# Queue order and operand scales in a fused GRU and RK4 recurrence

### What is the reference?

```python
# layer 1: GRU over 64 steps, x: (64, 64, 512), W_hh: (512, 1536)
gi = x @ W_ih + b_ih
gh = h @ W_hh + b_hh
r = sigmoid(i_r + h_r); z = sigmoid(i_z + h_z)
n = tanh(i_n + r * h_n)
h = (1.0 - z) * n + z * h              # output x + h
# layer 2: RK4 step of a coupled oscillator, its drive is x + h of layer 1
def _derivative(q, p, drive, coupling, bias):
    i_couple = jnp.tanh(q) @ coupling.T     # coupling: (512, 512)
    dq = q - q ** 3 / 3.0 - p + drive + i_couple + bias
    dp = EPSILON * (q + ALPHA - BETA * p)
    return (dq, dp)
q_next = q + DT / 6.0 * (dq1 + 2 * dq2 + 2 * dq3 + dq4)
p_next = p + DT / 6.0 * (dp1 + 2 * dp2 + 2 * dp3 + dp4)
q_next = jnp.clip(q_next, -CLAMP, CLAMP)
p_next = jnp.clip(p_next, -CLAMP, CLAMP)    # output adds q_next
```

### Which lines change?

The order of instructions in the queues of ScalarE, VectorE and GpSimd is changed. The high and low parts of h and of W_hh now carry one common scale each (2^6 and 2^8) in place of a low part scaled by 2^11 beside an unscaled high part; the splits of h and W_hh become one `scalar_tensor_tensor` each in place of a `tensor_tensor_reduce`, and the sums of the gates multiply by the joint scale. No buffer, no matmul and no transfer is added or removed.

```diff
...
+
+WHH_SCALE = 2.0 ** 8
+H_SCALE = 2.0 ** 6
+GATE_JOIN = 1 / (WHH_SCALE * H_SCALE)
...
                 act.wait_ge(h_ready, u) if u else act.wait_ge(cond_loaded, 16)
-                nc.scalar.activation(h16[:, :, HI], by_block(h[:, :]), ACT.Copy, scale=-1.0).then_inc(h_hi_ready, 1)
+                nc.scalar.activation(h16[:, :, HI], by_block(h[:, :]), ACT.Copy, scale=H_SCALE).then_inc(h_hi_ready, 1)
...
-            def old_b(t):
+            def new_b_drift(t):
...
                 times(b_drift[:, :], b[:, :], -HALF / BETA, b_drift_ready)
-                times(b_kept[:, :], b[:, :], B_KEPT, b_kept_ready)
...
             times(q_raw[:, :], h[:, :], UNIT, q_loaded)
-            old_b(0)
+            new_b_drift(0)
             act.wait_ge(gi_bias_ready, 2)
...
                 act.wait_ge(whh_loaded[i], 16)
-                split_hi(half_of(whh_hi, i), half_of(whh_raw, i), whh_hi_ready)
+                split_hi(half_of(whh_hi, i), half_of(whh_raw, i), whh_hi_ready, WHH_SCALE)
                 for g in range(2 * i, 2 * i + 2) if i < K + 2 else ():
...
                     hidden_hi(u)
+                    times(b_kept[:, :], b[:, :], B_KEPT, b_kept_ready)
                 if t > 0:
...
                 stage_begins(t, 1)
-                if u < T:
-                    gate_tanh(u, r_tanh, r_sum, r_sum_ready, r_ready, 0.5)
                 act.wait_ge(y_ready[1], t + 1)
...
                 times(q_third[:, 0, :], q_step_e[:, :], 1.0 / 3, q_third_ready)
+                if u < T:
+                    gate_tanh(u, r_tanh, r_sum, r_sum_ready, r_ready, 0.5)
                 for c, k in half_x_block_of(t):
...
                     gate_tanh(u, n_gate, n_sum, n_sum_ready, n_ready, 1.0)
+                    new_b_drift(u)
                     gate_tanh(u, z_tanh, z_sum, z_sum_ready, z_ready, 0.5)
-                    old_b(u)
             act.wait_ge(clip_ready, T)
...
                 dve.wait_ge(h_hi_ready, u + 1)
-                split_lo(h16[:, :, LO], by_block(h[:, :]), h16[:, :, HI]).then_inc(h_lo_ready, 1)
-
-            def gate_low(u, summed, ps, low_part, low_done, add, join=JOIN):
+                fma(h16[:, :, LO], by_block(h[:, :]), H_SCALE, h16[:, :, HI], h_lo_ready, ALU.subtract)
+
+            def gate_low(u, summed, ps, low_part, low_done, add, join=GATE_JOIN):
...
                 dve.wait_ge(low_done, u + 1)
-                tt(by_block(total[:, :]), sums(ps, K, HI), by_block(low_part[:, :]), ALU.add, done)
+                fma(by_block(total[:, :]), sums(ps, K, HI), GATE_JOIN, by_block(low_part[:, :]), done)
...
             def gate_n_low(u):
-                gate_low(u, n_done, ps_n, n_low, n_low_ready, by_block(n_bias[:, :]), JOIN / 2)
+                gate_low(u, n_done, ps_n, n_low, n_low_ready, by_block(n_bias[:, :]), GATE_JOIN / 2)
...
                 dve.wait_ge(n_low_ready, u + 1)
-                fma(by_block(n_hidden[:, :]), sums(ps_n, K, HI), 0.5, by_block(n_low[:, :]), n_hidden_ready)
+                fma(by_block(n_hidden[:, :]), sums(ps_n, K, HI), GATE_JOIN / 2, by_block(n_low[:, :]), n_hidden_ready)
...
+                if t:
+                    dve.wait_ge(clip_ready, t)
                 dve.wait_ge(e_ready, t + 1)
...
-
-            def tanh_parts(t, s, between):
-                tanh_hi(t, s, 0)
-                tanh_hi(t, s, 1)
-                between()
-                tanh_lo(t, s, 0)
-                tanh_lo(t, s, 1)
...
                 dve.wait_ge(whh_hi_ready, i + 1)
-                split_lo(half_of(whh_lo, i), half_of(whh_raw, i), half_of(whh_hi, i)).then_inc(whh_lo_ready, 1)
+                fma(half_of(whh_lo, i), half_of(whh_raw, i), WHH_SCALE, half_of(whh_hi, i), whh_lo_ready, ALU.subtract)
                 for g in range(2 * i, 2 * i + 2) if i < K + 2 else ():
                     store_gi(g)
-            tanh_parts(0, 0, lambda: cube(0))
+            tanh_hi(0, 0, 0)
+            tanh_hi(0, 0, 1)
+            tanh_lo(0, 0, 0)
+            tanh_lo(0, 0, 1)
+            cube(0)
             def split_coupling(k):
...
                 if t > 0:
-                    tanh_parts(t, 0, lambda: clip_q(t))
+                    tanh_hi(t, 0, 0)
                 drive(t)
                 if t > 0:
+                    tanh_hi(t, 0, 1)
+                    clip_q(t)
+                    tanh_lo(t, 0, 0)
+                    tanh_lo(t, 0, 1)
+                own_e(t)
+                if t > 0:
                     cube(t)
-                own_e(t)
                 if u < T:
...
-                tanh_parts(t, 1, lambda: stage_given(t, 1))
+                tanh_hi(t, 1, 0)
+                tanh_hi(t, 1, 1)
+                stage_given(t, 1)
+                tanh_lo(t, 1, 0)
+                tanh_lo(t, 1, 1)
                 stage_part(t, 1)
...
-                tanh_parts(t, 2, lambda: stage_given(t, 2))
+                tanh_hi(t, 2, 0)
+                tanh_hi(t, 2, 1)
+                stage_given(t, 2)
+                tanh_lo(t, 2, 0)
+                tanh_lo(t, 2, 1)
                 stage_part(t, 2)
...
-                tanh_parts(t, 3, lambda: end_b(t) if u < T else None)
+                tanh_hi(t, 3, 0)
+                if u < T:
+                    end_b(t)
+                tanh_hi(t, 3, 1)
+                stage_given(t, 3)
+                tanh_lo(t, 3, 0)
+                tanh_lo(t, 3, 1)
+                if u < T:
+                    gate_z_low(u)
                 stage_part(t, 3)
-                stage_given(t, 3)
-                if u < T:
-                    gate_z_low(u)
+                if u < T:
+                    gate_z_sum(u)
                 stage_rest(t, 3)
-                if u < T:
-                    gate_z_sum(u)
                 stage_end(t, 3, 0)
...
                 subtract(q_step[:, :], q[:, 1, :], q[:, 0, :], q_step_ready)
-                stage_b(t, 2)
                 pool.wait_ge(q_step_ready, t + 1)
                 add(q_step_e[:, :], q_step[:, :], e[:, :], q_step_e_ready)
+                stage_b(t, 2)
                 if t > 0:
...
                     gate_n_sum(u)
-                    h_less_n(u)
                     pool.wait_ge(b_raw_ready, t + 1)
                     nc.gpsimd.tensor_scalar(b[:, :], b_raw[:, :], B_MIN * UNIT, B_MAX * UNIT, op0=ALU.max, op1=ALU.min).then_inc(b_ready, 1)
+                    h_less_n(u)
                     drive_base(u)
...
```

More of the change, by code:

```diff
@@ L786, in _ @@
                 stage_end(t, 2, 1)
-                tanh_parts(t, 3, lambda: end_b(t) if u < T else None)
-                stage_part(t, 3)
+                tanh_hi(t, 3, 0)
+                if u < T:
+                    end_b(t)
+                tanh_hi(t, 3, 1)
                 stage_given(t, 3)
+                tanh_lo(t, 3, 0)
+                tanh_lo(t, 3, 1)
                 if u < T:
                     gate_z_low(u)
-                stage_rest(t, 3)
+                stage_part(t, 3)
                 if u < T:
                     gate_z_sum(u)
+                stage_rest(t, 3)
                 stage_end(t, 3, 0)
```

### What does the profiler show before the change?

How to read it: one execution, slowest core, us unless ns; L and a number is a source line. 1 busy time by engine, 2 the same in 40 slices (tenths; PEclk the granted TensorE clock), 3 DMA queues, 4 the chain that set the end, 5 groups by cost and what they waited for, 6 DMA issues and landing times.

```text
span 544.1 us, 37283 instructions; the slowest of 8 cores (543.0 to 544.5 us)
## 1 busy us (share of the span) xinstructions
PE 432.9 (80%) x14720; PEld 405.6 (75%) x14720; DVE 431.4 (79%) x3322; ACT 283.2 (52%) x1760; POOL 291.0 (53%) x1220
## 2 busy tenths in 40 slices
PE   2557788888887788888887888888888787878785
PEld 1547778787877777878787787887877787777774
DVE  3788878778877877887787787788888878887886
ACT  4755555555545555554554555555454545554553
POOL 0125555555555555555565555555555565555654
PEclk9859998999988999899998989899999989898998
DMA  8930000000000000000000000000000000000000
GB/s 213 286 123 5 4 9 5 11 4 5 10 4 10 4 9 5 4 9 7 9 4 10 4 5 10 4 9 5 9 6 5 10 4 10 4 9 5 10 4 8
DMA packets 6511, 11.85 MB, mean 22 GB/s; under 512 B 1216, under 2 KB 3264, under 8 KB 6336
## 3 DMA queue, kind: packets, MB, share of 16 engines
q1 hardware_dynamic: 6336, 9.47, 6.1%
HBM read 8.42 MB, written 1.05 MB: 17 GB/s over the span
## 4 chain that ended last, share of the span: by engine, by line
DVE 29%; POOL 26%; issue 20%; ACT 10%; PE 9%; SPq 3%; DMA 3%; POOLq 0%; DVEq 0%
PE ps_chain L302 9%; POOL given_base L807 6%; POOL y L810 6%; DVE th L631 6%; POOL b_next L807 5%; DVE q L672 4%; ACT ps_th L457 3%; POOL b_sum L807 3%; ACT z_tanh L448 3%; ACT q_third L469 3%; DMA cpl_raw<-cpl_in 3%; POOL q_step_e L807 3%; DVE ps_chain L546 2%; POOL q_step L810 2%; DVE z_part L550 2%
## 5 line engine op out<-in xcount | busy, mean ns | idle before, releaser
L302 PE MATMUL ps_chain<-th,cpl_lo 128*128 128x32 f16 x4096 | 144.8, 178 | 89.9 <-DVE th L631 82.2
L302 PEld LDWEIGHTS ps_chain<-th,cpl_lo 128*128 128x128 f16 x4096 | 120.5, 96 | 113.6 <-DVE th L631 109.3
L302 PE MATMUL ps_chain<-th,cpl_hi 128*128 128x40 f16 x4096 | 145.0, 181 | 0.0
L631 DVE TENSOR_SCALAR th<-ps_th 128x16 f16<-128x16 f32 x512 | 80.0, 173 | 76.4 <-ACT ps_th L457 61.7
L302 PEld LDWEIGHTS ps_chain<-th,cpl_hi 128*128 128x128 f16 x4096 | 123.2, 97 | 0.0
L457 ACT ACTIVATE ps_th<-q 128x16 f32<-128x16 f32 x384 | 60.8, 179 | 75.5 <-DVE q L672 73.2
L672 DVE TENSOR_REDUCE q<-ps_chain 128x16 f32<-128x48 f32 x384 | 69.1, 204 | 14.0 <-PE ps_chain L302 2.2
L289 PE MATMUL ps_rz<-h,whh_lo 128*128 128x32 f16 x2032 | 71.6, 177 | 6.1 <-DVE gi L553 4.9
L289 PE MATMUL ps_rz<-h,whh_hi 128*128 128x40 f16 x2032 | 72.1, 180 | 0.0
L807 POOL TENSOR_TENSOR b_next<-b,y_kappa 128x32 f32<-128x32 f32 x128 | 32.1, 251 | 66.2 <-ACT y_kappa L469 66.0
L289 PEld LDWEIGHTS ps_rz<-h,whh_lo 128*128 128x128 f16 x2032 | 61.1, 96 | 6.5 <-issue 5.1
(11 more groups left out here) (95 smaller groups left out, 971.7 us busy)
## 6 DMA issues: line engine op xcount, KB each, us to landing
wih_raw<-wih_in SPq DMA_DIRECT2D x8, 384.0 KB, 9.6
whh_raw<-whh_in SPq DMA_DIRECT2D x8, 384.0 KB, 12.6
x<-x_in SPq DMA_DIRECT2D x4, 256.0 KB, 13.9
cpl_raw<-cpl_in SPq DMA_DIRECT2D x4, 256.0 KB, 14.2
out<-x SPq DMA_DIRECT2D x16, 64.0 KB, 1.6
h<-cond_in SPq DMA_DIRECT2D x1, 16.0 KB, 10.4
bih<-bih_in SPq DMA_DIRECT2D x1, 6.0 KB, 9.4
bhh<-bhh_in SPq DMA_DIRECT2D x1, 6.0 KB, 9.0
```

Of the source, the lines that this page charges most:

```text
L302: mm = nc.tensor.matmul(th_sums(out_half)[:, groups, i * B:(i + 1) * B], weights[:, k, m * P:(m + 1) * P], th16[:, k, moving].rearrange("p ...
L631: nc.vector.tensor_scalar(th16[:, blocks(a), TH_HI], by_block(ps_th[a][:, 0:HB]), TH_SCALE[s], None, op0=ALU.mult).then_inc(th_hi_ready[a], 1)
```

### What were the times without the change?

| | before |
|---|---|
| median of 3 runs | 546.91 us (546.82 to 547.9) |
| the profiled execution's own time | 546.64 us |
| its span, slowest core | 544.1 us (cores: 543.0 to 544.5) |
| PE / PEld busy | 432.9 / 405.6 us (80% / 75%) |
| DVE busy | 431.4 us (79%) |
| ACT / POOL busy | 283.2 / 291.0 us (52% / 53%) |
| chain that ended last, by engine | DVE 29%; POOL 26%; issue 20%; ACT 10%; PE 9% |

### What happened to the run time?

Run time went down by 12.6%.

The changed kernel takes 478.17 us (median of 4 runs, 477.79 to 478.51) against 546.87 us before (546.46 to 547.9, 4 runs): ratio 0.8741, 95% interval 0.8726 to 0.8756, faster by 68.7 us. That is 1.07 us for each of the 64 time steps.

The account below looks back on a forecast made before the run. Bound by a loop of waits repeated 64 times, 7.89 us a step. Savings of 0.8, 0.25 and 0.1 sum to 1.15 us a step; 1.05 taken, times 64, is 67 us, so 480 us, between 469 and 497.

Parts of the forecast that it names:

- The wait between stages 1 and 2: GpSimd waits 1.07 us for y_kappa behind r_tanh; reordering shrinks stage 1 from 2.55 to about 1.75 us, 0.8 a step.
- The reason given for 1.75 us: Stage 2's tanh, at 303.67 before, can start as soon as r_tanh and the reduction allow, near 302.75.
- The end of stage 3: z_sum ahead of the last sum and early b_drift start z_tanh some 0.3 us sooner; reduction no longer waits: 0.25 us.
- The fused split of h: The fused split of h saves VectorE another 0.1 us a step.
- Stage 0: In the first stage clip, own_e and cube stand later than before, one reason to take 1.05 of 1.15 us a step.
- VectorE's load: VectorE would be busy for about 6.3 us of a 6.8 us step, so not all of the saving arrives.
- The strongest way to the other side: Denser TensorE work gets a lower clock; at 0.75 throughout, 8.13 us busy a step, some 562 us; slower given 0.03.

Follow-up runs that it names:

- the middle part: Kernel before with, in stage 1, only y_kappa and q_third ahead of r_tanh on ScalarE and q_step_e ahead of b_next on GpSimd: 499.73 us, ratio 0.9145.
- the end part alone: Kernel before with only stage 3's end reordered: b ahead of h_less_n, b_drift ahead of z_tanh, b_kept in next step, z_low and z_sum ahead of last sum: 528.31 us.
- middle and end: Kernel before with the stage 1 reorder and the order at the end of stage 3 together, stage 0 and scales as before: 482.14 us, ratio 0.8819.

### Why the prediction held, and which of its terms did not

**The main cause.** y_kappa stood behind r_tanh in ScalarE's queue, and r_tanh waited for r_sum of the running stage. GpSimd stood idle for 1.07 us in each step for y_kappa although its input was there, and the tanh of the next stage came late by as much as the rest of the chain behind it allowed. With this queue order alone changed (y_kappa, a constant times y, and q_third ahead of r_tanh) the kernel took 500.0 us against 546.5, which is 46 of the whole 69 us; with GpSimd's q_step_e moved forward as well it took 499.7. ScalarE's queue in stage 1 of the kernel before, core 1:

```profile
302.52 0.23 ACT L448 ACTIVATE r_tanh<-r_sum 128x32 f32<-128x32 f32 x1 [1.06 <-DVE r_sum L553]
302.66 0.21 ACT L469 ACTIVATE y_kappa<-y 128x32 f32<-128x32 f32 x1
```

ScalarE was idle for 1.06 us ahead of r_tanh, and in the last 0.88 us of it y, all that y_kappa needs, was there (from 301.64 on). The Trainium skill, PSUM — Partial Sum Buffer, section Engine vs sequencer instructions, says that the queues of ScalarE, VectorE and GpSimd are strict FIFO. This trace agrees: y_kappa started only at 302.66, behind r_tanh at 302.52.

**The wait between stages 1 and 2: forecast 0.8 us a step, 51 us.** The forecast was that with y_kappa and q_third out from behind r_tanh, and with q_step_e ahead of b_next on GpSimd, stage 1 falls from 2.55 to about 1.75 us. The cause was right and the size nearly: with that part alone the stage went from 2.59 to 1.79 us, and the kernel took 499.7 us, 46.7 less. The order on GpSimd counted for little of it: without it the kernel took 500.0 us.

The reason given for 1.75 us missed. It was that r_tanh and the reduction allow no earlier tanh. In a step of the kernel after, the tanh starts at 265.06, right behind r_tanh, but TensorE works on the n product until 265.56 and is busy for the whole 1.72 us of the stage. What stops stage 1 from getting shorter is TensorE's own work, which was 1.77 of its 2.55 us before; that the two reasons give nearly the same length is luck.

**The end of stage 3: forecast 0.25 us a step, 16 us.** The forecast was that z_sum ahead of the last sum and an early b_drift let z_tanh start 0.3 us sooner, so that the reduction no longer waits for it. Right cause: with b and b_drift ahead and z_low and z_sum early, alone, the kernel took 528.3 us, 18.2 us less, and stage 3 lost 0.34 us. The forecast was a little short.

**The fused split of h: forecast 0.1 us of VectorE a step, 6 us. This step failed.** It stood in the sum without a row for its size. With the common scales and fused splits alone the kernel took 548.2 us against 546.5, slower by 1.8 us (ratio 1.0025, 1.0013 to 1.0037), and with the whole new order but the old scales and splits it took 476.1 us, 2.0 us less than the changed kernel. The accumulator read of 0.08 us that went away ran beside the instruction behind it and cost nothing: that instruction starts 0.18 us after the split in the median of both kernels. Alone, the new scales lost most of their 1.8 us in a minority of steps, in which VectorE's queue was late in stage 0 (68 of 328 steps, 5 before). In the new order the loop is as long with either. What makes those steps late stays open; it does not go with the form of the split, as in the new order the old split has 61 of 387 such steps and the new one 13 of 385.

**Stage 0: forecast as a place of loss. This step failed too.** The prediction held 0.1 us a step back, in part because clip, own_e and cube would stand later than before. They do not: with the order in stage 0 added to the two main parts clip and cube start as far behind the first th as without it (0.31 us against 0.30, and 0.65 in both), and own_e, now ahead of cube, starts earlier (0.55 against 0.82). The kernel went from 482.1 to 476.1 us by it, a gain of 6.0. VectorE's queue shows e, which needs h and not q, in what was VectorE's wait between the two halves of th (the high part of the tanh); the shares of e and of own_e were not told apart.

**The other reason to hold back, VectorE's load, did not bite.** VectorE was forecast to be busy for 6.3 us of a 6.8 us step. In a step of 6.93 us of the kernel after it is busy for 6.01, and TensorE for 6.36; from 120 to 450 us on that core VectorE is busy for 88% and TensorE for 94% of the time.

So the sum, 67 us forecast and 68.7 measured, is as close as it is because errors cancel, and that is luck. Too much was put on the split (6 us gained, where some 2 were lost) and on the middle part (51, where 46.7 came); too little on stage 0 (6 gained, where the allowance of 6 us held back was in part for a loss there) and on the end of stage 3 (16, where 18.2 came). The two main parts were timed one by one and add up: 46.7 and 18.2 alone, 64.3 together.

**The strongest way to the other side** was a lower granted clock from denser matmuls. The opposite happened: the mean granted clock of the cores was 0.948 to 0.956 before and is 0.974 to 0.980. The price put on it was too high as well: it took TensorE's busy time to grow as the clock falls, 6.10 us divided by 0.75. In the kernel before, a stage 2, in which TensorE never waits, lasted 1.78 us at a mean clock of 0.71 and 1.62 us at 1.00, where that division would give 2.28.

### What carries over to other kernels?

- Look for an instruction whose input was ready long before it ran, and read who stands ahead of it in its queue: in a queue that works in order, a late input holds every ready instruction behind it, and the wait shows on another engine (here GpSimd's 1.07 us, caused in ScalarE's queue). Moving it cost nothing and gave 8.6%.
- Put work that is already ready into waits that are known to come (e between the two halves of th, in a new order of stage 0 that gave 6 us as a whole). If several waits lie on one loop, their savings add, and each can be timed alone.
- An instruction less is not time less. Read where its successor starts, not how long it is itself busy, and read it over many steps: the sum behind the fused split starts 0.18 us after it in the median, as with the old one, and 0.23 us after it in one late step.

### What did the runs show of the hardware that was not expected?

**The clock.** Of the 40 complete steps of core 1 of the kernel before between 120 and 450 us, 9 ran with a mean granted clock under 1.00, for a mean of 8.14 us against 7.92 us in the 31 others. Core 1 had the most: on all eight cores it was 44 of 326 steps, and 1 of 379 in the kernel after. One such step of the kernel before, the whole and its stages 1 and 2 (window, its length, busy time and count of each engine, granted clock, DMA):

```profile
core 1: us, PE busy (x) PEld busy (x) DVE busy (x) ACT busy (x) POOL busy (x), PEclk, DMA share, GB/s
291.57:299.62 8.05, 6.59 (x225) 6.27 (x225) 6.48 (x53) 4.08 (x29) 4.54 (x19) 0.79 0.05 13
...
293.41:295.96 2.55, 2.08 (x64) 1.97 (x65) 1.60 (x15) 0.92 (x7) 1.26 (x6) 0.54 0.01 3
295.96:297.74 1.78, 1.78 (x64) 1.78 (x65) 1.51 (x14) 0.90 (x7) 0.99 (x4) 0.71 0.16 46
```

With a mean of 0.54, so at the lower level of 1.2 GHz for most of it and at 2.4 GHz for the rest, stage 1 still lasts 2.55 us: the wait takes up the slower matmuls (2.08 us busy in place of 1.77). In stage 2, where TensorE sets the time, 0.71 costs 0.16 us (1.78 against 1.62). By the means, the lower clock cost core 1 some 0.05 us a step (7.97 less 7.92), 3 us in all, and the mean of the eight cores 0.03 us, 2 us in all, which the new order no longer pays. This is an estimate: it puts all that sets those steps apart down to the clock. No run isolates what brings the clock down; the kernels in which TensorE waits less have less of it (of all steps of the eight cores 44 of 326 before, 36 of 341 with the end part alone, 12 of 360 with the middle part alone, 0 of 376 with middle and end).

**VectorE beside GpSimd.** The same VectorE instruction on the same shapes takes two durations. The update of h in the kernel before and in the one after (duration in ns: shortest, median, longest):

```profile
L546 DVE SCALAR_TENSOR_TENSOR h<-z_part,n_gate x31: 237/241/244, 155.2 to 395.3; 128x32 f32<-128x32 f32 x31
```

```profile
L551 DVE SCALAR_TENSOR_TENSOR h<-z_part,n_gate x37: 180/190/193, 152.1 to 399.1; 128x32 f32<-128x32 f32 x37
```

Before, it starts at 307.13 while GpSimd's r_drift runs (307.07 to 307.32); after, r_drift has ended at 261.44 and the update starts at 261.70. The order at the end of stage 3, alone, is enough: there too r_drift has ended when the update starts, and its median is 191 ns, while with the common scales alone the two still meet and it is 241 ns. The Trainium skill, SBUF — State Buffer, section SBUF: two separate sides, says that a VectorE instruction with two SBUF inputs and a GpSimd instruction that reads SBUF share a port pair as an exclusive lock, so that the one that starts second fully blocks. The trace agrees that the two cost each other time, but the loss here is some 50 ns, less than the 190 ns for which r_drift still ran; it does not show for how long the pair was held. So an order of queues also moves which instructions meet, and some of the small differences between these kernels may come from that; no run separates it.
